# Second-layer expert products: high and low weights side by side, gate applied at the end by token

## The edit

The high and low parts of the second-layer weights lie side by side in one buffer, `w2_both`, in blocks of 128 + 128 columns. The high part of h is multiplied with both in one product of 256 columns, and the low part of h with the high block in one of 128, into a PSUM tile that is now 512 columns wide (before 256). The bias comes in by one product of 512 columns in place of two of 128, from a table widened by 128 columns of zeros. One VectorE reduction adds the two parts in place of two scalings by the gate; the gate is applied after the loop, by token. The register with the tile's owner is read once for each tile and kept for the second layer.

```diff
@@ -740,6 +740,9 @@
         N = B * S // 512
         order = ("10", "20", "11", "21")
 
+        def by_block(w):
+            return w[:, :].rearrange("p (h d) -> p h d", d=128)
+
         def q(n):
             return sb["qf"][:, n // 2, 16 * (n % 2):16 * (n % 2) + 16, :].rearrange("p t c -> p (t c)")
 
@@ -776,11 +779,11 @@
                     if e >= 2:
                         pool.wait_ge(w_lo, 2 * (e - 1))
                     nc.gpsimd.tensor_scalar(w1g[e % 2][:, :], w1[e % 4][:, :], colp[:, e:e + 1], None, ALU.mult).then_inc(w_gain, 1)
-                    nc.gpsimd.tensor_copy(sb["w2_hi"][:, e, :], w2[e % 4][:, :]).then_inc(w_hi, 1)
+                    nc.gpsimd.tensor_copy(sb["w2_both"][:, e, :, 0, :], by_block(w2[e % 4])).then_inc(w_hi, 1)
                     pool.wait_ge(w_gain, e + 1)
                     nc.gpsimd.tensor_copy(sb["w1_hi"][:, e, :], w1g[e % 2][:, :]).then_inc(w_hi, 1)
                     pool.wait_ge(w_hi, 2 * e + 2)
-                    nc.gpsimd.tensor_tensor(sb["w2_lo"][:, e, :], w2[e % 4][:, :], sb["w2_hi"][:, e, :], ALU.subtract).then_inc(w_lo, 1)
+                    nc.gpsimd.tensor_tensor(sb["w2_both"][:, e, :, 1, :], by_block(w2[e % 4]), sb["w2_both"][:, e, :, 0, :], ALU.subtract).then_inc(w_lo, 1)
                     nc.gpsimd.tensor_tensor(sb["w1_lo"][:, e, :], w1g[e % 2][:, :], sb["w1_hi"][:, e, :], ALU.subtract).then_inc(w_lo, 1)
                 nc.gpsimd.iota(limi[:, :, :], [[B * S, E], [256, 16]], base=0, channel_multiplier=0).then_inc(counted, 1)
                 nc.gpsimd.iota(jobi[:, :], [[256, 2 * B * S // 256 + E - 1]], base=0, channel_multiplier=0).then_inc(counted, 1)
@@ -889,7 +892,7 @@
                         return nc.vector.tensor_scalar(bs[0][:, :], bs[0][:, :], part(0), None, ALU.mult)
                     if i == 6:
                         return nc.vector.scalar_tensor_tensor(out=bs[0][:, :], in0=bs[1][:, :], scalar=part(1), in1=bs[0][:, :], op0=ALU.mult, op1=ALU.add)
-                    return nc.vector.scalar_tensor_tensor(out=sb["btab"][0:NSPLIT, :], in0=bs[2][:, :], scalar=part(2), in1=bs[0][:, :], op0=ALU.mult, op1=ALU.add)
+                    return nc.vector.scalar_tensor_tensor(out=sb["btab"][0:NSPLIT, 0:H + 128], in0=bs[2][:, :], scalar=part(2), in1=bs[0][:, :], op0=ALU.mult, op1=ALU.add)
 
                 for k in range(1, N + 5):
                     if k >= N + 1:
@@ -1161,7 +1164,7 @@
         mine, bcol = buf("mine", [128, NJ], BF16), buf("bcol", [128, NH, NJ])
         place = buf("place", [128, GR, 2, GT], mybir.dt.int32)
         ones, identb = buf("ones", [128, 128]), buf("identb", [128, 128], BF16)
-        w1s, w2s = ([sb[n + part] for part in ("_hi", "_lo")] for n in ("w1", "w2"))
+        w1s, w2b = [sb["w1" + part] for part in ("_hi", "_lo")], sb["w2_both"]
         row = [buf(f"xrow{i}", [128, NT, ROW]) for i in range(2)]
         tile = [buf(f"xt{i}", [128, 2, ROW]) for i in range(RING)]
         xt = [r[:, :, 0:128].bitcast(BF16) for r in tile]
@@ -1392,6 +1395,7 @@
                 def owner_of(j):
                     return nc.tensor.value_load(owner_i[0:1, j:j + 1], min_val=0, max_val=E - 1)
 
+                owners = {}
                 pe.wait_ge(owner_ready, 3)
                 for h in range(NH):
                     m = nc.tensor.matmul(ps_o[:, h, :], btab[:, 128 * h:128 * h + 128], mine[:, :], start=True, stop=True)
@@ -1401,7 +1405,7 @@
                     if j + 1 < NJ:
                         turn(j + 1)
                     if j < NJ:
-                        e = owner_of(j)
+                        e = owners[j] = owner_of(j)
                         pe.wait_ge(xf_ready, 2 * (j + 1))
                         if j >= 2:
                             pe.wait_ge(h_ready, NH * (j - 1))
@@ -1413,19 +1417,21 @@
                                 m.then_inc(h_done, 1)
                     if j >= 1:
                         i = j - 1
-                        e = owner_of(i)
+                        e = owners.pop(i)
                         pe.wait_ge(h_lo, 2 * (i + 1))
                         if i == 1:
                             pe.wait_ge(owner_ready, 4)
                         if i >= 2:
                             pe.wait_ge(y_ready, i - 1)
+                        nc.tensor.matmul(ps_y[i % 2].rearrange("p (a n) -> p a n", a=2), mine[:, i:i + 1].to_broadcast([128, 128]),
+                                         btab[:, H:H + 256].rearrange("p (a n) -> p a n", a=1).to_broadcast([128, 2, 256]), start=True, stop=False)
                         for a in range(2):
-                            p = ps_y[i % 2][:, 128 * a:128 * a + 128]
-                            nc.tensor.matmul(p, mine[:, i:i + 1].to_broadcast([128, 128]), btab[:, H:H + 128], start=True, stop=False)
+                            p = ps_y[i % 2][:, 256 * a:256 * a + 256]
                             for h in range(NH):
-                                for r, (b, c) in enumerate(PRODUCTS):
-                                    m = nc.tensor.matmul(p, hs[i % 2][b][:, h, 128 * a:128 * a + 128], chosen(w2s[c], e, h),
-                                                         start=False, stop=(h, r) == (NH - 1, 2))
+                                w = w2b[:, bass.ds(e, 1), h, :, :].rearrange("p a c n -> p (a c n)")
+                                nc.tensor.matmul(p, hs[i % 2][0][:, h, 128 * a:128 * a + 128], w, start=False, stop=False)
+                                m = nc.tensor.matmul(p[:, 0:128], hs[i % 2][1][:, h, 128 * a:128 * a + 128], w[:, 0:128],
+                                                     start=False, stop=(a, h) == (1, NH - 1))
                         m.then_inc(y_done, 1)
 
             @block.vector
@@ -1606,15 +1612,16 @@
                         if i >= RING:
                             dve.wait_ge(yr_free[i % RING], 32 * (i // RING))
                         dve.wait_ge(xf_ready, 2 * (i + 1))
-                        for a in range(2):
-                            m = nc.vector.tensor_scalar(yr[i % RING][:, a, :], ps_y[i % 2][:, 128 * a:128 * a + 128],
-                                                        xmeta[:, i, a, 1:2], None, ALU.mult)
-                        m.then_inc(y_ready, 1)
+                        parts = ps_y[i % 2].rearrange("p (a c n) -> p a c n", a=2, c=2)
+                        nc.vector.tensor_reduce(yr[i % RING][:, :, :], parts.rearrange("p a c n -> p a n c"), AX.X, ALU.add).then_inc(y_ready, 1)
                 for c in range(NG):
                     dve.wait_ge(yb_in[c % 3], 32 * (c // 3 + 1))
                     x = sb["x1"][:, 4 * c:4 * c + 4, :]
                     for k in range(2):
-                        nc.vector.tensor_tensor(x, yb[c % 3][:, k, :, :], x, ALU.add).then_inc(sum_ready, 1)
+                        for n in range(4):
+                            m = nc.vector.scalar_tensor_tensor(out=x[:, n, :], in0=yb[c % 3][:, k, n, :], scalar=row[k][:, 4 * c + n, 129:130],
+                                                               in1=x[:, n, :], op0=ALU.mult, op1=ALU.add)
+                        m.then_inc(sum_ready, 1)
                         dve.wait_ge(sum_ready, 2 * c + k + 1)
 
 
@@ -1650,9 +1657,10 @@
         prepare(nc, st, sb, inp, consts)
         learn(nc, st, sb)
         steps.close()
-        for k in ("w1_hi", "w1_lo", "w2_hi", "w2_lo"):
+        alloc("w2_both", [128, E, H // 128, 2, 128], BF16, stack=mem)
+        for k in ("w1_hi", "w1_lo"):
             alloc(k, [128, E, H], BF16, stack=mem)
-        alloc("btab", [128, H + 128], BF16, stack=mem)
+        alloc("btab", [128, H + 256], BF16, stack=mem)
         alloc("rst", [128, E, NT // 4], stack=mem)
         alloc("lim", [128, E, 16], stack=mem)
         alloc("job", [128, 2 * B * S // 256 + E - 1], stack=mem)
```

## The program it belongs to

```python
def _L1_ffn_ref(x, Wr, br, ln_g, ln_b, W1, b1, W2, b2):
    logits = xt @ Wr + br
    probs = jax.nn.softmax(logits, axis=-1)
    top_p, top_idx = jax.lax.top_k(probs, TOP_K)                  # TOP_K = 2, E = 8, D = 128, H = 512
    weights = top_p / top_p.sum(axis=-1, keepdims=True)
    xn = (xt - mu) * jax.lax.rsqrt(var + LN_EPS)
    xe = xn[None, :, :] * ln_g[:, None, :] + ln_b[:, None, :]
    h = jax.nn.gelu(jnp.einsum('end,edh->enh', xe, W1) + b1[:, None, :], approximate=False)
    y = jnp.einsum('enh,ehd->end', h, W2) + b2[:, None, :]
    sel = jnp.take_along_axis(jnp.transpose(y, (1, 0, 2)), top_idx[:, :, None], axis=1)
    out = (weights[:, :, None] * sel).sum(axis=1)
...
t = t + _L1_ffn_ref(_ln_t(t), ...)
```

## Baseline

| | before |
|---|---|
| time, median of 3 runs | 1069.92 us (1068.31 to 1069.99) |
| profiled execution, its own time | 1068.27 us |
| its span in the profile | 1066.4 us |
| granted TensorE clock, mean over the span | 0.877 |
| busy: PE, DVE, ACT, POOL | 787.0, 715.4, 641.8, 572.7 us |
| 920 to 960 us (in the expert loop): PE, DVE, ACT, POOL busy of 40 us | 37.65, 24.28, 26.85, 19.69 us |
| same stretch: granted clock, DMA share | 1.00, 0.26 |
| 1032 to 1066 us: PE, DVE busy of 34 us | 3.92, 13.49 us |

### One profiled run, no edit

One profiled execution on the slowest core, in us unless ns is written; L12 is line 12 of the kernel. 1 busy time (PEld: TensorE's weight loads), 2 busy tenths in 40 slices (PEclk: granted clock), 3 DMA queues, 4 the chain that ended last, 5 costly groups with the idle time before them and its releaser, 6 DMA issues. The chain is left out here.

```text
span 1066.4 us, 25122 instructions
## 1 busy us (share of the span) xinstructions
PE 787.0 (74%) x8188; PEld 489.1 (46%) x8188; DVE 715.4 (67%) x1806; ACT 641.8 (60%) x1446; POOL 572.7 (54%) x742
## 2 busy tenths in 40 slices
PE   2656888888888888888888599655466507999980
PEld 1345544454444544454444334220355405777760
DVE  0583688888888888888888733679477524555544
ACT  2443788888888788888878522168143405666650
POOL 0042577777777777777777678010017772555550
PEclk9875899999999999999999899977555558999995
DMA  9002999990000000000000041030001112222217
GB/s 214 0 1 67 178 199 160 67 6 0 0 0 0 0 0 0 0 0 0 0 0 0 1 121 40 2 97 1 0 8 51 49 54 61 71 72 71 72 48 240
DMA packets 107696, 52.03 MB, mean 49 GB/s; under 512 B 42480, under 2 KB 100488, under 8 KB 107648
## 3 DMA queue, kind: packets, MB, share of 16 engines
q1 hardware_dynamic: 101408, 41.31, 26.0%
q0 software_dynamic: 4544, 9.38, 2.7%
q10 hardware_dynamic: 1696, 0.72, 0.4%
HBM read 19.40 MB, written 29.44 MB: 46 GB/s over the span
## 5 line engine op out<-in xcount | busy, mean ns | idle before, releaser
L360 POOL TENSOR_TENSOR s_w<-l_kw,l_m 128x512 f32<-128x512 f32 x192 | 238.4, 1280 | 11.6 <-DVE l_m L511 11.6
L511 DVE SCALAR_TENSOR_TENSOR l_m<-l_m,l_eta,lp_g 128x256 f32<-128x256 f32 x512 | 219.5, 475 | 36.9 <-PE lp_g L623 26.0
L457 ACT ACTIVATE l_kw<-s_w,l_keep_lr 128x256 f32<-128x256 f32 x384 | 171.3, 507 | 0.0
L1318 POOL DMA_INDIRECT f_yg<-f_yr,f_xmeta x78 | 74.8, 959 | 86.5 <-DVE f_yr L1610 74.3
L1601 DVE TENSOR_TENSOR f_hs_lo<-f_hh,f_hs_hi 128x512 bf16<-128x512 f32 x78 | 50.4, 688 | 64.0 <-ACT f_hs_hi L1299 64.0
L1313 POOL DMA_INDIRECT f_xg<-f_xrow,f_place x64 | 62.5, 977 | 54.7 <-DVE f_place L1541 36.1
L1293 ACT ACTIVATE f_hh<-fp_v,f_bcol 128x256 f32<-128x256 f32 x156 | 61.1, 475 | 44.3 <-PE fp_v L1411 44.3
L450 ACT COPY l_wt<-lp_b 128x512 f32<-128x512 f32 x96 | 56.4, 588 | 27.8 <-PE lp_b L616 27.8
L365 POOL TENSOR_TENSOR l_kw<-s_w,l_keep 128x512 f32<-128x512 f32 x64 | 65.2, 1041 | 0.1
L616 PE MATMUL lp_b<-s_cst,s_w 128*128 128x128 f32 x384 | 62.2, 285 | 2.2 <-ACT s_w L498 1.3
L1427 PE MATMUL fp_y<-s_w_hi,f_hs_hi 128*128 x312 | 63.6, 223 | 0.0
(11 more groups left out here) (313 smaller groups left out, 2011.8 us busy)
## 6 DMA issues: line engine op xcount, KB each, us to landing
f_xg<-s_pad SPq DMA_DIRECT2D x1, 17280.0 KB, 107.2
f_xt<-f_xg SPq DMA_DIRECT2D x39, 130.0 KB, 2.2
r_w<-in_L_ffn_W_dram SPq DMA_DIRECT2D x16, 256.0 KB, 4.3
s_w<-f_yg SPq DMA_DIRECT2D x16, 256.0 KB, 4.2
xs<-in_x_dram SPq DMA_DIRECT2D x4, 512.0 KB, 9.2
out_dram<-s_x SPq DMA_DIRECT2D x8, 256.0 KB, 3.5
s_xsh<-t_xl SPq DMA_DIRECT2D x4, 448.0 KB, 3.5
f_yg<-f_yr,f_xmeta POOLq DMA_INDIRECT x78, 2.3
```

Source lines behind the costliest of these rows:

```text
L360: nc.gpsimd.tensor_tensor(W[k][:, half(h), :], KW[k][:, half(h), :], M[k][:, half(h), :], ALU.add).then_inc(w_ready[k], 1)
L457: m = nc.scalar.mul(KW[k][:, b, :], W[k][:, b, :], keep_lr[:, b:b + 1])
L511: i = nc.vector.scalar_tensor_tensor(out=M[k][:, b, :], in0=M[k][:, b, :], scalar=eta[:, b:b + 1], in1=ps_g[b][:, 0:256], op0=ALU.mult, op ...
L1318: nc.gpsimd.indirect_dma_start(sb["yg"][:, :], bass.IndirectOffsetOnAxis(ap=xmeta[:, j, a, 0:1].bitcast(mybir.dt.int32), axis=0), yr[j % R ...
```

## On the chip

Run time went down by 2.2%.

| | before | after |
|---|---|---|
| time, median | 1069.95 us (1066.84 to 1070.53, 6 runs) | 1045.39 us (1044.69 to 1046.69, 6 runs) |
| ratio of the times | | 0.9779, 95% interval 0.9768 to 0.9791 |
| span in the profile | 1066.4 us | 1043.2 us |
| first to last bias product of the expert loop, 38 periods | 892.14 to 1034.86, 3.756 us each | 892.24 to 1010.08, 3.101 us each |
| last evacuation of the loop to the end of the span | 1036.86 to 1066.4, 29.5 us | 1011.83 to 1043.2, 31.4 us |

The kernel is 24.6 us faster. The loop begins at the same moment in both traces and gives 38 x 0.655 = 24.9 us; the last stage takes back 1.9 us. Together that is 23.0 of the 23.2 us between the spans; the rest lies between the last bias product and the last evacuation (VectorE's copy of the result out of PSUM). The profiled executions took 1068.27 and 1045.01 us.

What follows compares the result with a forecast made beforehand. The prediction took TensorE's products, with gaps and a slow first half from instruction issue, to bound the expert loop. Sum: 1069.9 - 16 (loop) + 1.5 (last stage) = 1055 us, range 1045 to 1064.

Steps and rivals of the forecast that it cites:

- What bounded the loop: Expert loop of 39 tiles: TensorE sets the pace, its products alone form the chain of waits, 3.81 us per tile.
- The second-layer products: Second layer of each tile: block falls from 1.81 to 1.56 us, 0.25 us off, because less instruction issue is needed.
- The gap before the bias product: Ahead of each tile's bias product: reading the owner once closes part of the 0.53 us gap, counted as 0.18 us.
- the two savings add: Expert loop: 0.25 us from second-layer products and 0.18 us from the gap, together 0.43 us x 38 tiles = 16 us.
- VectorE stays off the path: Expert loop: VectorE's reduction takes perhaps 0.7 us in place of 0.60 us of two scalings and stays off the path.
- The last stage: After the loop: 1.42 us per chunk becomes 2.2 us; last chunk and the queue before it add 1.5 us.
- The way to the other side: Gap stays, wider operands' addresses keep products issue-bound, final stage becomes VectorE-bound, +3 us: 1073 us; slower given 0.03.

## Afterwards

### Why the prediction came out at the edge of its range

The forecast was 1055 us with a range of 1045 to 1064; 1045.39 us was measured. The direction and the place were right, the terms of the loop were too small, one of them by far.

**What bounded the loop: right, and the main cause of the 24.6 us.** The prediction said that TensorE's products paced the 39-tile loop, with gaps and a slow first half due to issue. TensorE's instruction queue ran short of lead over the array, that is, it was not far enough ahead of the products in progress. It had to read the tile's owner from memory into a register twice per tile (0.47 us each in the queue's records) and run two register operations for the second-layer weight addresses of each of the four h. After the change it reads once and runs one, and the period, from one tile's bias product (the one that brings the second layer's bias into PSUM) to the next tile's, falls from 3.756 to 3.101 us, 38 x 0.655 = 24.9 us.

Four stretches make up a period. Their means over 36 tiles, worked out from the starts of the products in each trace (us):

| kernel | second layer, from the bias product to the transposes | transposes, to the first layer | first layer, first to last product | last product of the first layer to the bias product |
|---|---|---|---|---|
| before | 1.825 | 0.277 | 1.210 | 0.474 |
| the whole change | 1.543 | 0.223 | 1.201 | 0.140 |
| before, with the owner kept | 1.646 | 0.256 | 1.206 | 0.134 |
| the change, with a second read | 1.534 | 0.223 | 1.201 | 0.288 |
| the change, with a second and a third read | 1.534 | 0.223 | 1.201 | 0.959 |
| before, with one address per h (the low part of the weights left out) | 1.531 | 0.223 | 1.201 | 0.364 |
| the same, with the owner kept | 1.467 | 0.224 | 1.201 | 0.182 |

Of the last stretch 0.11 us are the last product's own.

**The second-layer products, 0.25 us forecast: right.** From the bias product to the next transposes the block went from 1.81 to 1.54 us in one tile, 0.27 less, and from 1.825 to 1.543 in the mean, although it has 256 columns more. The cause that was named, issue of the instructions, was right; the runs sharpen it to addresses. With 26 narrow products kept and only the second address of each h dropped (the low part of the weights left out of the sum), the kernel took 1049.09 us and its first twelve products 0.75 us instead of 1.03.

**The gap before the bias product, 0.18 us forecast: the step that failed.** The prediction said that reading the owner once "should close part of the 0.53 us gap" and counted 0.18 us, without a working. The 0.53 us was the idle of one weight load; the array itself stood still there for 0.36 us in the mean. The gap closed nearly whole: the last stretch of the table fell from 0.474 to 0.140 us, 0.33 less, and the bias product now follows the first layer with no wait for issue. In one tile of each trace the saving was 0.45 (from the first product of the first layer to the bias product 1.31 us, 949.94 to 951.25, where it was 1.76, 950.97 to 952.73), more than the mean. With the owner kept and nothing else of the change the kernel took 1049.23 us, the period was 3.232 us and this stretch 0.134. A second term was missing: the same shortage also held up the transposes and the first layer, which became 0.06 us shorter together, and the sum had nothing for them. These two and 0.03 in the second layer are what the forecast of 16 us lacked against 24.9. The trace before held the price: the register read is 303 + 151 + 18 ns, it starts at 948.16 us and ends at 948.75, and the late weight load follows at 948.88.

**That the two savings add: right in the sum, but not as a rule.** Tried one at a time, each part alone is worth 0.524 us per tile (the wide layout with a second read: 1050.93 us, period 3.232 us), and both together 0.655. They draw on the same lead, as the table shows: the kept owner alone also takes 0.18 us out of the second layer, and the wide layout alone takes 0.19 us out of the gap. A part of what the kept owner gave by itself may be its cheaper addresses, four operations of 32 in place of 46 ns; that was not taken apart. With the wide layout a second read costs 0.131 us and a third 0.636 us (three reads: 1073.84 us, period 3.868 us). Wherever a read stood just ahead of the bias product, the product's weight load came 0.72 us (median) after its start, whatever the layout, so that only how early the read starts decides what it costs: 0.91 us (median) after the first product of the first layer before, 0.72 with the wide layout.

**VectorE stays off the path: nearly right.** Its reduction takes 0.69 us (0.7 forecast) in place of 0.60. But the low part of h, which was ready a microsecond early before, is now the last thing that the bias product gets: in 36 of 37 tiles its weight load comes 0.05 us after the low part is ready. In every second tile that holds up the array, 8.4 us of idle in 23 waits over the loop, those of products and of weight loads counted together. From a tile's first first-layer product through ScalarE and VectorE to its bias product it is 4.44 to 4.46 us in every tile, before 5.35 to 5.59. Each such path, with the second layer and the transposes behind it, spans two tiles: (4.45 + 1.77) / 2 = 3.11 us, the mean period of these tiles. With one address, the owner kept and 256 columns less the same path took 4.46 us, and the period was still 3.069 us, against 3.101. So this path seems to bound the loop now, a little ahead of TensorE's columns, as the array's own 1.54 + 0.22 + 1.31 is 3.07 us; no run made the path shorter.

**The last stage, +1.5 us forecast: right in size.** A chunk takes 2.31 us of VectorE instead of 1.42 (2.2 forecast), and the stage took 1.9 us more. With the gate left out it was 2.5 us shorter in the trace, but that kernel's time, 1045.03 us, does not show it; in the traced execution its loop happened to start 2.8 us later.

**The way to the other side**, 1073 us, needed the gap to stay and every product to keep the pace of issue. Neither did: the second layer took 1.54 to 1.55 us in every tile, and the gap closed.

The Trainium skill, Perfetto Trace Analysis, section Sequencer Loop, says that an engine's sequencer pushes engine instructions into a queue but executes control instructions itself. The order of the records agrees: after the change the read starts about 1.0 us ahead of the product that uses it, and before it the second read stood 0.72 us ahead of a late weight load. The Trainium skill, TensorE: Matmul & The Clock Gate, section Back-to-back issue gap, gives 56 ns for an isolated product of 128 columns and about 81 ns for a stream of weight load and product pairs. Here such a stream, a weight load for each product, took 0.67 / 12 = 0.056 us; the measurement decides.

### What to carry to other kernels

Where TensorE idles for "issue", look at its queue's own instructions: here a register read cost half a microsecond and more, an address a few tens of nanoseconds, and neither is seen as busy time. They cost nothing while the queue is ahead of the array and all of their time once it is not, so the first such instruction removed may be worth more than its duration and the second much less; price such edits together, and one at a time, before crediting either. Where a wait is put down to a producer, compare the producer's end with the start of what waited: here the view named VectorE for tiles in which its result had been ready 0.3 us, and the read was what the tile waited for. Work that is moved out of a loop where its engine had time to spare is paid for at the end, where it has less: 0.9 us more of VectorE in each of eight chunks cost 2 us.

### What the runs showed of the hardware that was not expected

- Reading one integer from SBUF into a TensorE register takes 0.30 us, 0.47 us with the two instructions that follow it, 0.59 us from the start of the first to the end of the last, and 0.64 us of TensorE's time in the period when nothing hides it (two reads against three).
- Four register operations of 32 ns for each tile, taken away, shortened the period by 0.454 us, more than three times their own 0.13 us. Such an operation and the weight load behind it start 0.06 us apart (949.056 and 949.117 us before), which makes 0.24 us of four; the rest was not taken apart.
- A product of 256 columns on two weight blocks and one of 128 cost 0.165 us together, three of 128 columns 0.167 us: at a granted clock of 1.00 the width itself cost nothing and gained nothing.
- Where the granted clock rises ahead of the loop differs between executions or kernels by enough to hide 2 us: it was 0.5 until 617.7 us in one trace and until 623.4 in another, which makes 1.00 against 0.83 in the window from 620 to 630 us.
